# Attention and feed-forward block: the opening computes q from raw rows, key banks become side units

### What is the reference?

```python
xn = layernorm(x)                              # no gain, no bias
q  = xn @ wq.T + bq                            # also the keys and the values
qh = q.reshape(16, b, s, 16)                   # 128 rows of one core hold whole heads
s  = softmax(qh @ qh.T / 16) @ qh              # 2,048 queries and keys of width 16 in a head
s  = s.reshape(b, s, 256) @ wu.T + bu
h  = layernorm(xn) * gamma + beta
y  = silu(h @ w1 + b1);  z = y @ w2 + b2       # w1, w2 from integers less 128, with scales
out = x + s * silu(xn + 0.5 * z)
```

### What does the change do?

q is no longer computed from normalised rows. The raw columns x_cols are multiplied by wq for all four groups in the opening, with wq sent in two halves on two DMA queues; the negative column sums of wq times each row's mean are added (centred), and the result is scaled by the inverse deviation and the bias added, from a bias copied over all partitions by a DMA. The first 4 of the 16 key chunks of the first group are spread before the first score; the other three banks are turned as side units. The two projection units and the two turns of xn that fed them go; the rows of q are split by VectorE after their turn; the hidden norm's deviation is worked out from the first norm's, and GpSimd makes its rows. Two turns of xn stand later, between the two feed-forward layers, and the first side units have chunks before which they may not stand.

```diff
-WARM = (34, 6, 6, 18)
-HIDDEN_STEPS = 6
-REST_STEPS = 10
+WARM = (9, 18)
+REST_STEPS = (2, 7)
...
-TURN_X, PROJECT_Q, ROWS_Q, TURN_H, TOP, FC1, FC2 = 0, 2, 4, 6, 8, 9, 9 + EH * FC
-SIDE = FC2 + EH * FC
+FC1_UNITS = [("fc1", f, k) for f in range(FC) for k in range(EH)]
+FC2_UNITS = [("fc2", h, f) for h in range(EH) for f in range(FC)]
+UNITS = [("keys", 1), ("keys", 2), ("turn_h", 0), ("turn_h", 1), ("turn_q", 0), ("turn_q", 1), ("keys", 3)]\
+    + FC1_UNITS[:3] + [("tops",)] + FC1_UNITS[3:] + [("turn_x", 0), ("turn_x", 1)] + FC2_UNITS
+EARLIEST = {("keys", 1): 1, ("keys", 2): 3, ("turn_h", 0): 5, ("tops",): 13}
...
-            if not wanted or weighed <= FIRST_SIDE or weighed - 1 >= CHUNKS - 1 or (c < 1 and g) or c > CH - 2:
+            if not wanted or not 0 < weighed < CHUNKS or (c < 1 and g) or c > CH - 2:
...
-            elif unit < SIDE:
-                places[i, behind_chunks] = unit, weighed - 1, halves.stop - 1
+            elif unit < SIDE and weighed >= EARLIEST.get(UNITS[unit], 0):
+                places[i, behind_chunks] = UNITS[unit], weighed - 1, halves.stop - 1
...
-        query_bank = [bank[4], acc_ps[0]]
-        key_bank = [bank[5], acc_ps[1], acc_ps[0], acc_ps[1]]
-        x0_ps, q0_ps, top0_ps = bank[0][:, 0:EH * P], bank[1][:, 0:EMB], bank[3][:, 0:P]
+        query_bank = [bank[4], bank[5]]
+        key_bank = [bank[2], acc_ps[1], acc_ps[1], acc_ps[1]]
+        raw_ps = [bank[0][:, 0:EMB], acc_ps[0][:, 0:EMB], acc_ps[0][:, EMB:2 * EMB], acc_ps[1][:, 0:EMB]]
+        w_sum_ps, top0_ps = bank[1][:, 0:EMB], bank[3][:, 0:P]
...
             sp.dma_start(x_in[:, 0, :], x_rows[0]).then_inc(x_loaded[0], 16)
-            sp.dma_start(wq_sb[:, :, :], wq_t).then_inc(wq_loaded, 16)
-            sp.dma_start(bq_sb[:, :], bq_row).then_inc(bq_loaded, 16)
+            sp.dma_start(wq_sb[:, 0, :], wq_t[:, 0, :]).then_inc(wq_loaded[0], 16)
             for g in range(1, GROUPS):
                 sp.dma_start(x_in[:, g, :], x_rows[g]).then_inc(x_loaded[g], 16)
             sp.dma_start(cols[:, :], columns).then_inc(cols_loaded, 16)
...
-            sp.dma_start(xT[:, :, :], x_cols.rearrange("h p n -> p h n")).then_inc(late_loaded, 16)
...
-                sp.wait_ge(q_hi_ready, EH)
+                sp.wait_ge(q_hi_ready, 1 if g < LATER else 2)
                 stack(g, q_hi, (0, 2), (0, 1))
-                sp.wait_ge(q_lo_ready, EH)
+                sp.wait_ge(q_lo_ready, 1 if g < LATER else 2)
...
+            for half in range(2):
+                pool.tensor_scalar(spread_queries(0, half), q0_hi[:, half * CH // 2:(half + 1) * CH // 2, :].bitcast(F32).unsqueeze(2)
+                                   .to_broadcast([P, CH // 2, 2, HD]), 1.0, 0.0, ALU.mult, ALU.add).then_inc(query_hi_spread, 1)
+            pool.wait_ge(own_diag_ready, 1)
+            pool.tensor_scalar(spread_keys(0, REST_KEYS), row_part(0, REST_KEYS), 1.0, 0.0, ALU.mult, ALU.add)\
+                .then_inc(key_hi_spread[1], 1)
+            round_weights(0)
+            def normalise_rows(dst, first, done):
+                for g in range(GROUPS):
+                    pool.tensor_scalar(dst[:, g, :], x_in[:, g, :], ln_mv[:, g, 0:1], ln_rstd[:, first + g:first + g + 1],
+                                       ALU.subtract, ALU.mult).then_inc(done, 1)
+            pool.wait_ge(ln_step[1], 2 * LATER + 2 + 2 + 3 * NEWTON)
+            normalise_rows(hn, GROUPS, hn_ready)
+            for g in range(1, GROUPS):
+                pool.wait_ge(q_rows_ready, g)
+                pool.tensor_copy(values[:, g, :, 0:HD].rearrange("p (c h) d -> p h c d", h=EH),
+                                 q_rows[:, g, :].rearrange("p (h d c) -> p h c d", h=EH, d=HD)).then_inc(values_ready, 1)
+                square(g)
             for h in range(EH):
...
+                pool.wait_ge(side_free, side_count(0, ("turn_h", h)))
                 pool.tensor_scalar(hT_hi[:, h, :], hT[:, h, :], 1.0, 0.0, ALU.mult, ALU.add).then_inc(hT_hi_ready, 1)
                 pool.wait_ge(hT_hi_ready, h + 1)
                 pool.tensor_tensor(hT_lo[:, h, :], hT[:, h, :], hT_hi[:, h, :].bitcast(F32), ALU.subtract)\
                     .then_inc(hT_lo_ready, 1)
+            normalise_rows(xn, 0, xn_ready)
...
+            act.dma_start(xT[:, :, rows_of(0)], x_cols[:, :, rows_of(0)].rearrange("h p n -> p h n")).then_inc(x0_cols_loaded, 16)
+            act.dma_start(wq_sb[:, 1, :], wq_t[:, 1, :]).then_inc(wq_loaded[1], 16)
+            act.dma_start(xT[:, :, P:ROWS], x_cols[:, :, P:ROWS].rearrange("h p n -> p h n")).then_inc(x_cols_loaded, 16)
+            act.dma_start(bq_bc, bq_rows).then_inc(bq_loaded, 16)
             act.wait_ge(ones_ready, 1)
             act.activation(warm_exp[:, :], ones[:, 0:1], ACT.Exp)
-            act.wait_ge(x0_turned, 1)
-            act.activation(xnT[:, :, rows_of(0)], x0_ps.rearrange("p (h n) -> p h n", h=EH), ACT.Copy)\
-                .then_inc(xnT_ready[0], 1)
+            act.wait_ge(w_sum_in_psum, 1)
+            act.activation(minus_w_sum, w_sum_ps, ACT.Copy).then_inc(w_sum_saved, 1)
             act.wait_ge(q0_hi_ready, 1)
-            act.activation(key_rows[:, :, :, 0, :], q0_hi[:, :, :].bitcast(F32).unsqueeze(2)
-                           .to_broadcast([P, CH, 2 * COPIES, HD]), ACT.Copy).then_inc(key_hi_spread, 1)
+            act.activation(spread_keys(0, FIRST_KEYS), row_part(0, FIRST_KEYS), ACT.Copy).then_inc(key_hi_spread[0], 1)
+            act.wait_ge(values_ready, 1)
+            act.activation(q_sq[:, 0, :].rearrange("p (c d) -> p c d", d=HD), values[:, 0, :, 0:HD], ACT.Square)\
+                .then_inc(q_sq_ready, 1)
             act.wait_ge(q0_lo_ready, 1)
...
+            for half in range(2):
+                act.activation(spread_queries(1, half), q0_lo[:, half * CH // 2:(half + 1) * CH // 2, :].bitcast(F32).unsqueeze(2)
+                               .to_broadcast([P, CH // 2, 2, HD]), ACT.Copy).then_inc(query_lo_spread, 1)
+            act.wait_ge(raw_in_psum, 3)
+            act.activation(q_rows[:, 1:3, :].rearrange("p g e -> p (g e)"), acc_ps[0], ACT.Copy).then_inc(raw_saved, 1)
+            act.wait_ge(query_bank_turned, 1)
+            act.activation(queries[:, 0, 0:4, :].rearrange("p c n -> p (c n)"), query_bank[0], ACT.Copy)\
+                .then_inc(queries0_ready[0], 1)
...
+            def centre_first():
+                dve.wait_ge(raw_in_psum, 1)
+                dve.wait_ge(w_sum_saved, 1)
+                dve.scalar_tensor_tensor(out=raw_ps[0], in0=minus_w_sum, scalar=ln_mv[:, 0, 0:1], in1=raw_ps[0],
+                                         op0=ALU.mult, op1=ALU.add).then_inc(first_centred, 1)
+            def centre(g, raw):
+                dve.scalar_tensor_tensor(out=q_rows[:, g, :], in0=minus_w_sum, scalar=ln_mv[:, g, 0:1], in1=raw,
+                                         op0=ALU.mult, op1=ALU.add).then_inc(centred, 1)
+            def scaled(out, layout):
+                return dve.scalar_tensor_tensor(out=out, in0=raw_ps[0].rearrange(layout, h=EH, d=HD),
+                                                scalar=ln_rstd[:, 0:1], in1=bq_bc.rearrange(layout, h=EH, d=HD),
+                                                op0=ALU.mult, op1=ALU.add)
...
+            def rest_norm():
+                step = ln_step[1]
+                for g in range(1, GROUPS):
+                    dve.wait_ge(x_loaded[g], 16)
+                    dve.bn_stats(stats[:, g, :], x_in[:, g, :]).then_inc(step, 1)
                     yield
...
+                for g in range(1, GROUPS):
+                    dve.wait_ge(step, g)
+                    dve.bn_aggr(ln_mv[:, g, :], stats[:, g, :]).then_inc(step, 1)
+                    yield
+                dve.wait_ge(step, 2 * LATER)
+                dve.wait_ge(raw_in_psum, GROUPS)
+                centre(3, raw_ps[3])
+                yield
+                dve.wait_ge(raw_saved, 1)
+                for g in range(1, 3):
+                    centre(g, q_rows[:, g, :])
+                    yield
+                dve.tensor_scalar(ln_half[:, 1:GROUPS], ln_mv[:, 1:GROUPS, 1], EPS, -0.5, ALU.add, ALU.mult).then_inc(step, 1)
+                yield
+                dve.tensor_scalar(ln_half[:, GROUPS:2 * GROUPS], ln_mv[:, :, 1], -0.5 * (1.0 + EPS), -0.5 * EPS * EPS,
+                                  ALU.mult, ALU.add).then_inc(step, 1)
+                yield
+                yield from inverse_deviation(step, 2 * LATER + 2, 1, 2 * GROUPS)
+                dve.wait_ge(step, 2 * LATER + 2 + 2 + 3 * NEWTON)
+                for g in range(1, GROUPS):
+                    dve.wait_ge(centred, LATER)
+                    dve.scalar_tensor_tensor(out=q_rows[:, g, :], in0=q_rows[:, g, :], scalar=ln_rstd[:, g:g + 1], in1=bq_bc,
+                                             op0=ALU.mult, op1=ALU.add).then_inc(q_rows_ready, 1)
+                    yield
...
-            for _ in layer_norm(x_in, xn, PARTS[0], ln_step[0], x_loaded, xn_ready[0]):
-                pass
```

(159 more changed lines are left out.)

335 lines of the change are left out of this document (132 added, 203 removed).

### Where does the old version spend its time?

The page is one execution under the profiler, slowest core; times in us unless marked ns, Lnnn a source line. Parts: engine busy times, 40 slices in busy tenths (PEclk is TensorE's granted clock), DMA queues, the critical chain, the costliest instruction groups (busy, mean ns, idle before and its releaser), DMA issues.

```text
span 174.2 us, 3285 instructions; the slowest of 8 cores (171.3 to 174.2 us)
## 1 busy us (share of the span) xinstructions
PE 156.9 (90%) x993; PEld 62.1 (36%) x993; DVE 85.0 (49%) x201; ACT 142.3 (82%) x145; POOL 39.3 (23%) x52
## 2 busy tenths in 40 slices
PE   5978889998799989999999999999999899888770
PEld 5957323332323322433332234333232233222160
DVE  1776617687843795244444942235667126200070
ACT  3033899778869999899999999899999999999700
POOL 4020000345670312144433130000100005840000
PEclk9996999999999999999999999999999999999997
DMA  5895000017999999990000000000000000030001
GB/s 113 215 326 197 4 0 0 0 39 136 120 125 111 117 131 110 112 98 2 0 0 4 0 2 2 0 4 0 0 4 0 0 0 0 6 90 0 0 9 38
DMA packets 9591, 9.21 MB, mean 53 GB/s; under 512 B 1121, under 2 KB 8802, under 8 KB 9314
## 3 DMA queue, kind: packets, MB, share of 16 engines
q1 hardware_dynamic: 9570, 8.94, 34.0%
HBM read 3.70 MB, written 0.52 MB: 24 GB/s over the span
## 4 chain that ended last, share of the span: by engine, by line
PE 64%; issue 12%; ACT 10%; DVE 10%; POOL 0%; DVEq 0%; ACTq 0%; POOLq 0%
PE accs L1091 24%; PE scores L1051 16%; ACT ring L518 10%; PE accs L1033 6%; PE accs L1043 6%; PE accs L928 4%; PE accs L1008 2%; PE accs L1107 1%; PE scores L928 1%; DVE own_diag L606 1%; PE accs L938 1%; DVE ln_rstd L580 1%; DVE ln_tmp L575 1%; DVE w_top L782 1%; DVE hn L585 1%
## 5 line engine op out<-in xcount | busy, mean ns | idle before, releaser
L518 ACT ACTIVATE ring<-scores,shift 128x1024 f32<-128x1024 f32 x128 | 133.4, 1128 | 10.3 <-PE scores L1051 9.5
L1091 PE MATMUL accs<-ring,values 128*32 128x512 f32 x512 | 68.2, 604 | 5.9 <-ACT ring L518 5.3
L1051 PE MATMUL scores<-queries,keys 64*128 64x512 f32 x256 | 47.6, 449 | 0.0
L1051 PEld LDWEIGHTS scores<-queries,keys 64*128 64x128 f32 x256 | 19.6, 186 | 52.7 <-issue 52.7
L710 DVE SCALAR_TENSOR_TENSOR u<-accs,s_quarter,u 128x512 f32<-128x512 f32 x16 | 12.0, 751 | 20.5 <-PE accs L1043 20.5
L1091 PEld LDWEIGHTS accs<-ring,values 128*32 128x32 f32 x512 | 10.5, 107 | 28.7 <-issue 28.4
L443 POOL TENSOR_SCALAR y_hi<-xn 128x512 fp32r<-128x512 f32 x8 | 4.9, 618 | 36.9 <-DVE xn L691 36.9
L682 DVE SCALAR_TENSOR_TENSOR y_pre<-accs,cols,y_pre 128x512 f32<-128x512 f32 x8 | 6.0, 750 | 12.0 <-PE accs L1033 12.0
L732 DVE STREAM_TRANSPOSE acc_T<-accs 128x256 f32<-128x256 f32 x8 | 3.1, 428 | 17.4 <-PE accs L1091 17.4
L445 POOL TENSOR_TENSOR y_lo<-xn,y_hi 128x512 fp32r<-128x512 f32 x8 | 10.4, 1298 | 1.2
L928 PE MATMUL accs<-ident 128*128 128x128 f32 x46 | 8.5, 364 | 1.9 <-POOL ident L393 1.9
(11 more groups left out here) (107 smaller groups left out, 125.7 us busy)
## 6 DMA issues: line engine op xcount, KB each, us to landing
w_int<-fc_q SPq DMA_DIRECT2D x2, 1024.0 KB, 9.5
keys<-q_hi SPq DMA_DIRECT2D x12, 128.0 KB, 6.7
keys<-q_lo SPq DMA_DIRECT2D x12, 128.0 KB, 7.9
queries<-q_hi SPq DMA_DIRECT2D x12, 64.0 KB, 6.6
queries<-q_lo SPq DMA_DIRECT2D x12, 64.0 KB, 7.9
x_in<-x_rows SPq DMA_DIRECT2D x4, 128.0 KB, 3.5
xT<-x_cols SPq DMA_DIRECT2D x1, 512.0 KB, 12.3
out_cols<-res SPq DMA_DIRECT2D x4, 128.0 KB, 1.8
```

The lines of the kernel that those rows point to most:

```text
L518: act.activation(ring[:, n % RING, :], score_ps[n % SCORE_SLOTS], ACT.Exp, bias=0.0 if again else shift[:, g:g + 1], scale=SCALE).then_inc ...
L1051: mm = pe.matmul(target[:, b * QT:(b + 1) * QT], keys[half, g, c, :], queries[half, g, 4 * h:4 * h + 4, :].rearrange("p c n -> p (c n)"), ...
L1091: mm = pe.matmul(acc_ps[g % 2][q * VW:(q + 1) * VW, :], values[:, g, c, :], ring[:, (2 * t + q // 2) % RING, q % 2 * QT:(q % 2 + 1) * QT], ...
```

### How long did it take before?

| what | value |
|---|---|
| time, median of 3 | 175.25 us (175.11 to 175.29) |
| time of the profiled execution | 175.83 us |
| its span, slowest core | 174.2 us (cores 171.3 to 174.2) |
| PE, ACT, DVE, POOL busy | 156.9, 142.3, 85.0, 39.3 us |
| exponentials, 128 of 128 x 1024 | 133.4 us busy |
| weighing products, 512 | 68.2 us busy |
| score products, 256 | 47.6 us busy |

### What was expected?

Time was to come from the opening and first head group, ScalarE's 9.5 us of score waits capping the latter; later groups, TensorE and ScalarE nearly full, stay. 175.25 - 4.0 - 3.5 + 0.3, near 168.0 us; 8 in 10 between 165.3 and 171.8.

### Faster or slower?

Change in run time: +2.0%.

The changed kernel takes 178.63 us against 175.18 us of the kernel before on the same chip: 2.0% slower (ratio 1.0202, 95% interval 1.0176 to 1.0228). The profile is that of its slowest core, as before.

What follows compares the result with a forecast made beforehand.

Steps and rivals of the forecast that it cites:

- the sum: Whole kernel: 175.25 - 4.0 (opening) - 3.5 (first head group) + 0.3 (last group), near 168.0 us.
- the term for the first head group: First exponential to chunk 16's weighing, 41.4 us: projection units become turns of about half, waits go; 3.5 us gained.
- first step, the earlier start of q_hi: Opening: raw products need only the loads, centred rows ready about 9.4 us, so q_hi starts sooner than 11.34.
- the unlikely side: Opening: loads as slow as the old x_cols load, 12.3 us to land; 177 us; chance of slower 0.08.
- The opening's second step, from q_hi to the first exponential: Opening, 6.54 us before: 0.85 us less for the low spread, 1.4 us less for key and query banks.
- The spread of the low parts: Opening, between q_hi and the first exponential: 1.14 us for low key parts falls to a quarter, 0.85 us less.
- The 1.4 us that were estimated for one key bank and one query bank less: Opening: one bank of each less is turned and copied before the first score; estimated at 1.4 us.
- The wait of 1.00 us that the forecast named: First head group: the wait for own_diag and hT, with shorter ones like it, should go.
- the later groups stayed as they were: Groups after the first: TensorE and ScalarE are both nearly full there, so their time stays.
- the 0.3 us that the sum took for one side unit more in the last group: Last group: one side unit more costs about 0.3 us.
- The forecast's way to the other side: Slow loads put q_hi near 15, first exponential at 19.5; VectorE's norm chain cancels first-group gain: 177 us; slower 0.08.

### Why was the prediction wrong?

The forecast was 168.0 us, a gain of 7.2; the kernel lost 3.4 (178.63 us after 175.18). Two costs that the sum did not hold made it slower, each shown by a run that takes it away: rows moved to GpSimd (3.8 us) and a longer filler at the end (1.95 to 2.2 us). Without both, the change gains 1.65 us, so the sum's own gains, 4.0 us in the opening and 3.5 in the first head group, were too large as well.

- **The main cause: the hidden norm's rows (hn) went to GpSimd, and TensorE's next unit waits for them.** The step that failed is the term for the first head group: the prediction counted what that group loses (units halved, old waits gone, 3.5 us gained) and no wait that comes in. GpSimd takes 1.30 us for each of four 128x256 rows, 5.2 us in sequence; the turn of these rows is the third of the units that TensorE executes between the chunks, and TensorE, which keeps its order, stood 2.29 us for them, then ran 3.4 us at a granted clock of 0.55. ScalarE waited 3.67 us in one place. With these rows on VectorE, at 0.41 us each, the kernel went from 1.0202 to 0.9986 of the time before, 3.8 us, of which the traces show some 3 as an earlier start of the second head group. The price on GpSimd could not be read from a row of the same operation; the nearest rows of before were a GpSimd 128x512 operation with constants at 0.62 us and one with two tensors at 1.30. VectorE's price could: it made the four rows in 1.38 us. The Trainium skill, "GPSIMD Engine Reference", section Engine selection, advises VectorE for elementwise work and calls GpSimd about 2x slower for two inputs and about at line rate for one. For this form, one tensor and two scalars per row, the trace shows 1.30 us against 0.41, a factor of 3, so "line rate" does not hold here.
- **The filler at the end was overlooked.** The prediction let everything behind the first group stand. But the helper that makes filler products was changed for the opening (products of ones need no identity), and the same helper is called before the last projection. The 18 products there grew from 2.13 to 4.18 us and outlasted the 2.0 us of VectorE's work that they cover; the last projection started 1.9 us after its input. With the old filler the changed kernel went from 1.0202 to 1.0075, 2.2 us; the kernel before, with the new filler alone, went to 1.0111, 1.95 us.
- **The opening gained 1.4 us on the slowest cores, not 4.0, and most of that was clock. Its first step, the earlier start of q_hi, failed.** The forecast had two steps: q_hi, the high part of q with which the way to the first score begins, starts 1.9 us sooner, and the way from there to the first exponential gets 2.2 us shorter. It put the centred rows at 9.4 us, "if the bias rows land by then", and kept the late landing for the unlikely side. On the slowest core q_hi started at 11.55, no earlier than before (11.34; by the medians of the cores 10.9 after 11.0), since a statistic waited 1.16 us for rows of x and q_hi 1.47 us for the bias. Loading the bias first made the kernel slower (0.9976 of the time before, against 0.9906, with both costs removed), because the raw columns then landed later and TensorE's clock fell on seven cores. Holding back the loads of the feed-forward weights until the bias had landed gave 0.9858, with an interval that overlaps that of 0.9906. The Trainium skill, "DMA: Bandwidth & Descriptors", section Issuing engines are not separate DMA queues, says that DMAs of different issuing engines run on the same 16 DMA engines and interleave; the trace agrees: with 768 KB of loads issued by ScalarE beside them, the four loads of x rows took 5.6 us to land (median) where they took 3.5.
- **The opening's second step, from q_hi to the first exponential, failed too, though 1.6 us of the forecast 2.2 seem to be there.** It took 4.92 us after 6.54, but this is luck: the slowest core of the kernel before had a granted clock of 0.76 in this stretch, that of the changed kernel the full one. Cores of the kernel before with full clock took 5.17, so the work itself was shortened by 0.25 us. The spread of the low parts did fall by 0.85 us, as forecast; but VectorE, which now scales and adds the bias as it writes q_hi and the values, takes 0.67 us for each instead of 0.42 and 0.41, and the spread starts 1.97 us after q_hi instead of 1.19. The 1.4 us that were estimated for one key bank and one query bank less came to 0.2 at full clock (2.70 us from the first turn of keys to the first exponential, then 2.50). Nor did the better clock stay: in three further profiles with the same opening three of the eight cores had the lower one. Why the clock was better in this profile stays open.
- **The first group would have gained 0.7 us, not 3.5, even without the wait.** The term compared the 41.4 us from the first exponential to the weighing of chunk 16, the first of the second group, with 33.2 us for 32 exponentials, and took nearly half of the gap as removable. But 34 exponentials end before that weighing, and ScalarE's idle pieces in the stretch were 4.6 us in all (1.03, 1.03, 0.93, 1.43 and 0.20); the rest of the 8.2 us is in the main the two exponentials more, a tanh and the lead from an exponential to its weighing. With both costs removed the stretch takes 40.67 us and still has idle pieces of 3.4 us. The wait of 1.00 us that the forecast named is gone, but TensorE waits 0.88 and 0.75 us for VectorE elsewhere, and 1.2 us for the queries of group 1. These queries hang on a chain: from the first issue of their loads to the first scores that use them it is 18.3 us (36.81 to 55.15 us). The turn of q that starts the chain stands fifth among the units. That an earlier turn would shorten the group is argued from these rows; it was not tried.
- **What was right:** the later groups stayed as they were (105.2 and 105.1 us from chunk 16's weighing to the last exponential); the 0.3 us that the sum took for one side unit more in the last group does not show there. The forecast's way to the other side, to 177 us, named late loads and a long norm chain on VectorE. Its number lies near the measured one, but not by its way: q_hi started at 11.55, where it had put 15. The norm chain had a part in the stall, since GpSimd stood 9.9 us until VectorE's deviations were there and began its rows at 27.5 us; the 3.8 us that a run could take away are GpSimd's.

### What carries over to other kernels?

When work moves to another engine, price it by that engine's rows of the same form of operation, and ask which in-order queue waits for its last piece; a unit on a full engine must not be ready later than its slot. When a helper is changed, follow all of its calls: here a change made for the start cost 1.9 us at the end. And when an opening is cut to "only the loads", list the bytes ahead of each wait, since the loads become its critical path: speeding up one only moved the wait to the next. Compare a stretch before and after only between cores with the same granted clock: here 1.6 us looked like saved work, of which cores at full clock show 0.25.

### What did the runs show of the hardware that was not expected?

- GpSimd's subtract-and-multiply with two scalars per partition took 1.22 to 1.50 us for 128x256, while its multiply-and-add with two constants took 0.62 us for 128x512, twice the size. VectorE took 0.41 us for the former.
- A plain fp32 product of 128x128 by 128 columns left two records and took twice the time of a transpose of the same size: 18 of them 4.18 us, 18 transposes 2.13.
- A stop of 2.29 us of TensorE was followed by 3.4 us at a mean granted clock of 0.55, and one of 3.27 us by 5.4 us at 0.50. In the second case 12 raw products took 5.46 us. But a stop of 2.40 us before the same products, in the opening of the changed kernel, was followed by full clock, and they took 2.83 us: the length of the stop alone did not decide it.
- With the same opening in the same execution, cores of the kernel before differed by 1.4 to 1.7 us between q_hi and the first exponential (5.16 and 5.17 at full clock, 6.5 to 6.8 at 0.75 or 0.76). TensorE had stood 2.5 to 2.6 us just before on the two cores with the full clock, and 1.9 to 2.1 us on the six others.
